# A third stack copied by VectorE, and sums, roundings and arctanh chains in another order, in a fused tower on eight cores

### What does this kernel compute?

```python
h = _L0_tok_ref(x, ...)                       # state-space kernel: h[16, 256, 512]
h = _layernorm(h + _L0_attn_ref(h, ...))      # pre-norm attention, 16 heads of 32, rotary, softmax
h = _layernorm(h + _L0_ffn_ref(h, ...))       # silu(x W1) * (x W2), then W3, hidden 2048

def _ternary_quant(w):                        # for each of the three matrices
    s = jnp.mean(jnp.abs(w))
    return jnp.round(jnp.tanh(w / (s + EPS))) * jnp.arctanh(s)
```

### Which lines change?

VectorE copies stack 6 as well as 3 and 7. ScalarE scales x of channel 1 (`x_out`) after two of the second matrix's four sums; it squashes two quarters of the third matrix before channel 1's first exponentials, one after them and the last before the last ones. VectorE rounds the first matrix's last quarter behind the opening's stacks, the second matrix's quarters in channel 0 (the last between stacks 3 and 6 instead of among channel 1's row maxima), and the third's in channel 1. Channel 1's row maxima come behind the last context of channel 0. GpSimd runs the second series and the third arctanh's start and first halving before channel 0's inverse deviation, and the second halving before the two powers. In tile 0 VectorE normalises behind the second product and ScalarE squares x behind the third silu.

```diff
@@ -758,7 +758,7 @@
 
         PAIRS = [slice(0, 2), slice(2, 4)]
         RING0, CTX0 = 4, 6
-        STACKS, STACKS_OF_DVE = 8, (3, 7)
+        STACKS, STACKS_OF_DVE = 8, (3, 6, 7)
         STACKS_OF_ACT = tuple(i for i in range(STACKS) if i not in STACKS_OF_DVE)
 
         a_const = sem("a_const")
@@ -793,9 +793,9 @@
         def stack_out_done(eng, c, i):
 
             if i in STACKS_OF_DVE:
-                eng.wait_ge(a_tout7, 2 * (c + 1) + STACKS_OF_DVE.index(i) + 1)
+                eng.wait_ge(a_tout7, len(STACKS_OF_DVE) * (c + 1) + STACKS_OF_DVE.index(i) + 1)
             else:
-                eng.wait_ge(a_tout, 6 * (c + 1) + STACKS_OF_ACT.index(i) + 1)
+                eng.wait_ge(a_tout, len(STACKS_OF_ACT) * (c + 1) + STACKS_OF_ACT.index(i) + 1)
 
         def values_in_sbuf(eng, c):
 
@@ -889,18 +889,17 @@
                 if c == 1:
                     for _ in range(Arctanh.HALVINGS - 1):
                         front.arctanh.halve(pool, second)
+                    front.arctanh.series(pool, second)
+                    front.arctanh.start(pool, third)
+                    front.arctanh.halve(pool, third)
                 if prev:
                     norm.inverse_deviation(pool, c - 1)
                 if c == 1:
                     for t in range(TT):
                         front.first_gains(pool, t, t)
-                if c == 1:
-                    front.arctanh.series(pool, second)
+                    front.arctanh.halve(pool, third)
                     front.power(pool, 0)
                     front.power(pool, 1)
-                    front.arctanh.start(pool, third)
-                    for _ in range(Arctanh.HALVINGS - 1):
-                        front.arctanh.halve(pool, third)
                 if not direct(c):
                     for g in range(4):
                         sum_keys(g)
@@ -1011,6 +1010,8 @@
                     if j >= 2:
                         pe.wait_ge(a_red, 8 * c + j - 1)
                     else:
+                        if j == 0:
+                            stack_out_done(pe, c - 1, STACKS_OF_ACT[-1])
                         stack_out_done(pe, c - 1, 6 + j)
                     q0 = (j % 2) * P
                     for h in range(4):
@@ -1170,16 +1171,21 @@
                                        scale=SCALE).then_inc(a_exp, 1)
 
                 if c == 0:
-                    for i in range(weights.QUARTERS):
+                    for i in range(2):
                         weights.sum_abs(act, 1, i)
                     x_out(Ring(-1), 0)
+                    for i in range(2, weights.QUARTERS):
+                        weights.sum_abs(act, 1, i)
                     for i in range(weights.QUARTERS):
                         weights.squash(act, 1, i)
                 if nxt:
                     high(c, 0)
+                if c == 1:
+                    weights.squash(act, 2, 0)
+                    weights.squash(act, 2, 1)
                 exps(0)
                 if c == 1:
-                    weights.squash(act, 2, 0)
+                    weights.squash(act, 2, 2)
                 if nxt:
                     high_again(0)
                 exps(1)
@@ -1192,12 +1198,10 @@
                         front.sum_squares(act, 0, t, t)
                 exps(2)
                 if c == 1:
-                    weights.squash(act, 2, 1)
+                    weights.squash(act, 2, 3)
                 if nxt:
                     high_again(1)
                 exps(3)
-                if c == 1:
-                    weights.squash(act, 2, 2)
                 if nxt:
                     for i in STACKS_OF_ACT:
                         stack_out(c, i)
@@ -1275,10 +1279,11 @@
                 rotate(dve, r, 1, a_rope[1], 0)
                 stack_out(-1, 3)
                 low_parts(dve, -1, 1)
-                weights.round(dve, 0, 3)
                 for t in range(TT):
                     values_out(t)
+                stack_out(-1, 6)
                 stack_out(-1, 7)
+                weights.round(dve, 0, 3)
 
             def channel(c, nxt, prev):
                 r = Ring(c)
@@ -1294,14 +1299,12 @@
                     bank, s, m = r.of("O", t)
                     norm.residual(dve, c - 1, t, bank, ring_full[s], ring_free[s], m + 1)
 
+                if prev:
+                    context_out(c - 1, 3)
                 for j in range(8):
                     row_max(j)
-                    if prev and j == 0:
-                        context_out(c - 1, 3)
                     if prev and j == 1:
                         values_from_ring(Ring(c - 1), c - 1, 1)
-                    if prev and j == 2:
-                        weights.round(dve, 1, 3)
                     if c == 1 and j == 6:
                         weights.invert(dve, 2)
                     if prev and j == 4:
@@ -1312,31 +1315,31 @@
                         qk_out(r, j // 2 - 1)
                     if c == 0 and j == 3:
                         weights.invert(dve, 1)
+                if c == 0:
+                    weights.round(dve, 1, 0)
                 dve.wait_ge(a_mT, c + 1)
                 dve.tensor_copy(mrow[KM:KM + HEADS, :], bank16(CTX0 + 1)[KM:KM + HEADS, 0:S]).then_inc(a_m1, 1)
                 dve.wait_ge(a_m1, c + 1)
                 dve.tensor_copy(QT[KM:KM + HEADS, :, :], mrow[KM:KM + HEADS, :].unsqueeze(1).to_broadcast([HEADS, HEADS, S])).then_inc(a_mrow, 1)
                 if nxt:
                     qk_out(r, 2)
+                    weights.round(dve, 1, 1)
                     qk_out(r, 3)
                     dve.wait_ge(a_rope[0], 4 * (c + 2))
                     rotate(dve, r, 1, a_rope[1], c + 1)
-                if c == 0:
-                    weights.round(dve, 1, 0)
+                    weights.round(dve, 1, 2)
                 if prev:
                     residual(1)
                     norm.statistics(dve, c - 1)
                     norm.normalise(dve, c - 1)
+                    weights.round(dve, 2, 0)
+                    weights.round(dve, 2, 1)
                 context_out(c, 0)
                 if nxt:
                     low_parts(dve, c, 1)
-                if c == 0:
-                    weights.round(dve, 1, 1)
                 if c == 1:
                     front.largest(dve, 0)
                 context_out(c, 1)
-                if c == 0:
-                    weights.round(dve, 1, 2)
                 if c == 1:
                     front.largest(dve, 1)
                 context_out(c, 2)
@@ -1345,16 +1348,17 @@
                         front.scales(dve, t, t)
                         front.factor(dve, t)
                 if c == 1:
-                    weights.round(dve, 2, 0)
+                    weights.round(dve, 2, 2)
                 if nxt:
                     stack_out(c, 3)
+                    weights.round(dve, 1, 3)
                     values_from_ring(r, c, 0)
+                    stack_out(c, 6)
                     stack_out(c, 7)
                 else:
                     context_out(c, 3)
                 if c == 1:
-                    weights.round(dve, 2, 1)
-                    weights.round(dve, 2, 2)
+                    weights.round(dve, 2, 3)
                     front.quantise_second(dve, 1)
 
             front.dve_start(dve)
@@ -1832,10 +1836,10 @@
                     quantise_hidden(T - 1)
                 silu(1)
                 square(T, 0)
+                silu(2)
                 if T == 0:
 
                     front.sum_squares(act, c + 1, t, T + 2)
-                silu(2)
                 if not ahead:
 
                     square(T, 1)
@@ -1856,8 +1860,6 @@
                     front.inputs_out(act, T + 1, 1 - t)
                 square(T, 2)
                 square(T, 3)
-                if T == 0:
-                    weights.squash(act, 2, weights.QUARTERS - 1)
 
             run(tile)(act)
             quantise_hidden(2 * B - 1)
@@ -1912,16 +1914,13 @@
                         norm.residual(dve, B - 1, i, *last)
                     norm.statistics(dve, B - 1)
                 value(0)
-                if T == 0:
-                    norm.normalise(dve, B - 1)
                 if back == 2:
                     residual(c - 1, t, T - 2)
-                if T == 1:
-
-                    weights.round(dve, 2, weights.QUARTERS - 1)
                 if ahead and T:
                     front.largest(dve, T + 1)
                 value(1)
+                if T == 0:
+                    norm.normalise(dve, B - 1)
                 if ahead and T:
                     front.scales(dve, 1 - t, T + 1)
                     front.factor(dve, 1 - t)
```

### Where does the old version spend its time?

The page is one execution under the profiler, slowest core; times in us unless marked ns, Lnnn a source line. Parts: engine busy times, 40 slices in busy tenths (PEclk is TensorE's granted clock), DMA queues, the critical chain, the costliest instruction groups (busy, mean ns, idle before and its releaser), DMA issues.

```text
span 275.9 us, 5100 instructions; the slowest of 8 cores (270.9 to 275.9 us)
## 1 busy us (share of the span) xinstructions
PE 201.3 (73%) x1972; PEld 102.4 (37%) x1972; DVE 201.7 (73%) x345; ACT 161.9 (59%) x243; POOL 161.6 (59%) x256
## 2 busy tenths in 40 slices
PE   0002065878989972999999980769999398989871
PEld 0001033645534561444446530334444134444430
DVE  4999997999486864264799593465994479698983
ACT  2976358578512797094574920169735299687730
POOL 3768995589088873037668730038587686663600
PEclk9999999559998886688888886566888768899999
DMA  5895980000199140000056309500000000001011
GB/s 143 258 355 215 290 319 4 5 2 5 25 265 293 52 152 0 2 0 0 1 152 186 122 11 198 173 1 2 0 0 2 0 0 1 0 0 40 0 44 70
DMA packets 7654, 23.38 MB, mean 85 GB/s; under 512 B 1600, under 2 KB 1728, under 8 KB 6464
## 3 DMA queue, kind: packets, MB, share of 16 engines
q1 hardware_dynamic: 7632, 23.08, 27.4%
HBM read 19.67 MB, written 1.05 MB: 75 GB/s over the span
## 4 chain that ended last, share of the span: by engine, by line
PE 35%; POOL 17%; DVE 17%; issue 14%; ACT 12%; DMA 4%; POOLq 0%; DVEq 0%; ACTq 0%
PE ps L930 16%; DMA slot<-L_ffn_w 3%; PE ps L1778 3%; PE ps L962 3%; PE ps L437 2%; ACT w L147 2%; PE ps L1063 2%; PE ps L1084 2%; PE ps L1018 2%; ACT w L454 1%; DVE w L686 1%; POOL f_u3b L1733 1%; DVE ps L683 1%; PE ps L232 1%; ACT va L454 1%
## 5 line engine op out<-in xcount | busy, mean ns | idle before, releaser
L930 PE MATMUL ps<-wi,xT 128*128 128x512 f32 x80 | 45.4, 718 | 5.1 <-ACT xT L1128 5.1
L1789 PE MATMUL ps<-w,wi 128*128 128x512 f16 x128 | 34.0, 426 | 4.7 <-DVE f_vb L1909 4.6
L169 ACT ACTIVATE slot<-slot,w_inv 128x2048 f32<-128x2048 f32 x12 | 23.7, 2001 | 8.0 <-DVE w_inv L165 8.0
L1289 DVE TENSOR_REDUCE mneg<-ps 128x4 f16<-128x1024 f32 x16 | 19.0, 1216 | 11.6 <-PE ps L1018 11.6
L930 PEld LDWEIGHTS ps<-wi,xT 128*128 128x128 f32 x80 | 17.2, 228 | 23.9 <-issue 18.2
L1733 POOL TENSOR_TENSOR f_u3b<-f_vb,wi 128x512 f32<-128x512 f32 x15 | 19.2, 1288 | 10.8 <-ACT f_q3b L1808 6.2
L1169 ACT ACTIVATE PT<-ps 128x1024 f32<-128x1024 f32 x16 | 15.5, 1023 | 12.6 <-PE ps L1084 12.6
L1789 PEld LDWEIGHTS ps<-w,wi 128*128 128x128 f16 x128 | 13.2, 106 | 24.0 <-issue 11.7
L408 PE MATMUL ps<-va,mats 128*128 128x256 f32 x16 | 7.5, 580 | 16.6 <-DVE va L654 16.6
L437 PE MATMUL ps<-w 128*32 128x32 f32 x512 | 12.1, 217 | 8.0 <-POOL first_of_third L581 4.8
L1256 DVE RECIPROCAL cf<-ps 128x256 f32<-128x256 f32 x8 | 14.0, 1751 | 3.9 <-PE ps L1068 3.9
(11 more groups left out here) (259 smaller groups left out, 573.1 us busy)
## 6 DMA issues: line engine op xcount, KB each, us to landing
slot<-L_ffn_w SPq DMA_DIRECT2D x12, 1024.0 KB, 7.6
wi<-L_attn_W_in SPq DMA_DIRECT2D x4, 768.0 KB, 9.5
f_re<-w SPq DMA_DIRECT2D x4, 288.0 KB, 3.0
f_im<-w SPq DMA_DIRECT2D x4, 288.0 KB, 3.4
wo<-L_attn_W_out SPq DMA_DIRECT2D x1, 1024.0 KB, 7.7
wi<-L_ffn_g SPq DMA_DIRECT2D x1, 1024.0 KB, 12.2
out<-X SPq DMA_DIRECT2D x4, 256.0 KB, 2.0
small<-s4d_c SPq DMA_DIRECT2D x1, 512.0 KB, 4.3
```

The source lines that it names most:

```text
L169: act.activation(self.piece(i), self.piece(i), ACT.Tanh, scale=self.inv[:, w:w + 1]).then_inc(self.squashed, 1)
L930: ins = pe.matmul(ps[:, bank, :], xT[:, k, tok], wi[:, k, cols], start=(k == 0), stop=(k == KD - 1))
L1289: dve.tensor_reduce(mneg[:, j % 2, 4 * (j // 2):4 * (j // 2) + 4], ps[:, PAIRS[j % 2], :].rearrange("p b (h k) -> p (b h) k", h=2), AX.X, ...
L1789: ins = pe.matmul(ps[:, 2 * i + j % 2, :], qT[:, t, i, k, :], wT[:, k, 512 * j:512 * j + 512], start=(k == 0), stop=(k == KD - 1))
```

### How long did it take before?

| | us |
|---|---|
| time before, median of 2 runs (276.47 to 277.29) | 276.88 |
| the profiled execution: its own time | 278.05 |
| its span on the slowest core (cores: 270.9 to 275.9) | 275.9 |
| busy PE / VectorE (DVE) / ScalarE (ACT) / GpSimd (POOL) | 201.3 / 201.7 / 161.9 / 161.6 |

### What was expected?

Three short waits that end late while TensorE stands still were taken to bind; 3.5 + 9 + 2 + 5 = 19.5 us off 276.9 us gives 257.4 us. Expected 257.5 us, range 250 to 267.

### Faster or slower?

Run time went down by 6.9%.

| | before | after |
|---|---|---|
| median, us | 277.26 (276.47 to 278.51, 10 runs) | 258.96 (257.22 to 259.49, 11 runs) |
| after to before | | 0.9313, 95% interval 0.9273 to 0.9353 |
| span of the slowest core, us | 275.9 | 257.2 (cores 254.7 to 257.2) |
| busy PE / DVE / ACT / POOL, us | 201.3 / 201.7 / 161.9 / 161.6 | 200.1 / 204.8 / 160.5 / 165.3 |

The account below looks back on a forecast made before the run.

Parts of the forecast that it names:

- First wait: Channel 0: TensorE waits 5.11 us for x of channel 1, scaled behind four sums; scaling it sooner gains 3.5 us.
- 1 us taken back: Channel 0: the first matrix's fourth rounding and the last load come some 4 us later, which costs 1 us.
- Third stack on VectorE: Copying the third stack on VectorE (0.69 us) instead of ScalarE (1.02 us) only trades idle time for idle time.
- Second wait: Channel 1's row maxima: a late rounding delays a load and holds TensorE 7.86 us; rounding some 10 us sooner gains 9 us.
- A clock that stays near 0.8 behind it: Behind channel 1's row maxima: granted clock near 0.8 instead of 0.53 to 0.6, gaining 2 us more.
- Third wait: Feed-forward start: GpSimd's third arctanh precedes the inverse deviation, TensorE waits 4.56 us; reordering gains 5 us, VectorE returning some.
- way to no gain: The later load moves the wait for sums into channel 0 and TensorE's clock is 0.6 to 0.7 throughout: 275 us.

Follow-up runs that it names:

- three of the moves alone: Kernel before with x of channel 1 scaled behind two sums, second matrix's last rounding behind stack 3, GpSimd's arctanh order and tile 0's normalisation moved: 261.33 us (0.9386).

### Why was the prediction right: three waits removed, and where its steps missed?

The main cause: a 1 MB load of the third matrix had been waiting for one 1.2 us rounding that VectorE did among channel 1's row maxima; ScalarE's last sum, TensorE's sum over partitions and, behind it in TensorE's order, the last scores waited for that load. With this rounding alone moved ahead the kernel before went from 276.86 to 268.85 us; with it alone put back the changed kernel went from 258.96 to 265.8 us, and TensorE stood still 7.72 us there again. The forecast had this wait and two lesser ones removed, and with each of the other two put back the kernel took 5.6 and 3.1 us more, so the mechanism is right. The total, 257.5 us forecast and 258.96 us measured, came this near in part by luck. Point by point:

- **First wait, 3.5 us forecast (3.8 us for two sums, a better clock perhaps, 1 us taken back for a later load).** With the scaling put back behind all four sums the kernel took 264.51 us, 5.6 us more. In the trace TensorE gained 4.7 us to the start of the projection that needs this x: 0.9 us is the third stack's (next point), and 3.8 us is the two sums, the same 3.8 us that the kernel with three of the moves alone gained there (16.8 to 13.1 us). In the projection it gained 0.8 us more (5.76 us instead of 6.53 us), on the slowest cores; on the others it takes 5.6 to 6.5 us before and 4.5 to 5.8 us after. What was mis-sized is the 1 us taken back: the later load held ScalarE 0.74 us and TensorE not at all, as the projection (to 110.4 us) was still running when the fourth sum ended at 109.2 us.
- **Third stack on VectorE, "trades idle time for idle time", 0 us.** This step failed. The first scores of channel 0 had to wait for the last stack, and two engines copying side by side finish sooner than one behind another: the scores start 0.9 us earlier. It is read in the wait of one TensorE row for ScalarE, 1.35 us with the stack on ScalarE and 0.44 us with it on VectorE; the stack wasn't run by itself.
- **Second wait, 9 us.** TensorE's stretch from channel 1's first scores to its seventh fell from 19.3 to 9.6 us: 9.6 us, on the slowest cores. On the others it had taken 15.6 to 18.9 us, and in the kernel's time the rounding is worth 6.8 us (put back) to 8.0 us (moved alone). VectorE's row maxima and TensorE then set the pace, as forecast; the seventh scores came at 159.4 us instead of 174.3 us.
- **A clock that stays near 0.8 behind it, 2 us.** Mis-sized. The stretches of 10 us from 160 and 170 us have a clock of 0.69 and 0.72 in the changed kernel. TensorE no longer idles 8 us there, but it still stands still 0.72 and 1.65 us around the transposed maxima and 0.29 us before the second scores, and products behind them run slow: 16 products of one kind take 1.94 us at 169.1 us and 1.26 us at 173.9 us. From the seventh scores to the first feed-forward product 1.3 us were gained, not 2.
- **Third wait, 5 us, of which VectorE gives some back.** From the first product to the first hidden transposes TensorE gained 5.4 us. With GpSimd's arctanh order and VectorE's normalisation put back the kernel took 262.05 us, 3.1 us more, and 4.4 us of that stretch came back. In the whole change 0.7 us of the 5.4 goes with the squash and ScalarE's order in this tile, which the forecast had counted here: with three of the moves alone, and these two left as they were, the stretch took 16.8 us instead of 16.1 us. The loss later was real, but not VectorE's: TensorE's waits in the last tiles didn't grow, its products ran at a lower clock (next point).
- **What the sum left out: 2.7 us at the end.** The forecast had no term for it. The clock falls from 1.00 to 0.81 near 82.5 us of the trace, ahead of everything that was changed, and rises to 1.00 some 160 us later, near 242 us, in both kernels, so the further a kernel has got by then, the more of its last tiles has run at 0.81. The last tile's 32 products took 8.57 us instead of 7.07 us. The forecast's way to no gain had a lower clock all through; what came is a rise that doesn't move with the work. It isn't bought by idle time in the first tile either, since the run that brought this back kept 8.58 us for the last tile's products.

Up to the first hidden transposes the trace gained 22.0 us, 2.5 us more than the forecast's sum of 19.5 us, and behind them it lost 2.7 us, for which the sum had no term. The two nearly cancel, and this is the luck in the total. What the third stack, the context ahead of the maxima, the squashes and the other roundings are worth together is 2.6 us, by the kernel with three of the moves alone at 261.33 us beside 258.74 us.

The waits of this case agree with what the Trainium skill advises in “Perfetto Trace Analysis”, section “Optimization Strategies”: when the matmul engine idles behind others, work on the engines that hold up the critical path. Here it was enough to move that engine's instructions: VectorE is busier than before (204.8 against 201.7 us) and the kernel 18.3 us faster.

### What carries over to other kernels?

Look for short instructions that release a load, and place them by when the load must land, not by where their engine seems free: 1.2 us in the wrong place cost 7 to 8 us here. Where an engine runs in program order, a step that nobody needs yet (a sum, a chain of one-column operations) belongs behind the one that TensorE waits for, even if total work stays the same. Work out the time of each stretch from TensorE's rows before adding the gains, and do not take the clock of one stretch into another: here the clock rose at a moment that the gains didn't move, so work brought ahead of it ran slower.

### What did the runs show of the hardware that had not been expected?

**A clock that rises some 160 us behind its fall, whatever runs then.** On core 6 the granted clock rose from 0.81 to 1.00 between 240 and 243 us in the kernel before, in the changed one and in the one with GpSimd's order and tile 0's normalisation put back, which stood at different work then; in the first and the last of these TensorE had been busy without a gap in the 3 us ahead of it. It had fallen between 82 and 83 us in all three. The stretches around the fall, core 6 of the kernel before:

```profile
80.00:82.00 2.00, 2.00 (x6) 0.95 (x5) 1.96 (x4) 0.00 (x0) 1.92 (x2) 1.00 1.07 408
82.00:83.00 1.00, 1.00 (x3) 0.41 (x2) 0.92 (x6) 0.57 (x2) 0.40 (x1) 0.93 1.06 401
83.00:85.00 2.00, 2.00 (x5) 0.89 (x4) 1.97 (x4) 1.61 (x4) 1.87 (x2) 0.81 1.11 283
```

In the changed kernel cores 2 and 3 had the fall and the rise some 11 us sooner, both of them. Core 2:

```profile
71.00:74.00 3.00, 3.00 (x133) 1.90 (x132) 1.13 (x2) 0.78 (x2) 0.00 (x0) 0.84 0.05 11
...
228.00:231.00 3.00, 3.00 (x13) 1.30 (x12) 2.31 (x7) 2.04 (x5) 1.53 (x3) 0.81 0.17 64
231.00:234.00 3.00, 3.00 (x16) 1.33 (x14) 1.85 (x8) 1.59 (x2) 0.35 (x1) 1.00 0.00 0
```

**VectorE and GpSimd slowing each other.** In the changed kernel two roundings of the third matrix run beside GpSimd's gains:

```profile
169.96 2.30 DVE L176 TENSOR_SCALAR first_of_third<-slot 128x2048 f16<-128x2048 f32 x1
...
172.37 2.10 DVE L176 TENSOR_SCALAR slot<-slot 128x2048 f16<-128x2048 f32 x1
```

```profile
169.74 3.65 POOL L1430 TENSOR_TENSOR wi<-X,wi 128x512 f32<-128x512 f32 x2 [0.73 <-DVE X L1604]
173.35 3.51 POOL L1430 TENSOR_TENSOR qs<-X,wi 128x512 f32<-128x512 f32 x2
```

The same gains in the kernel before:

```profile
184.86 2.69 POOL L1426 TENSOR_TENSOR wi<-X,wi 128x512 f32<-128x512 f32 x2 [0.73 <-DVE X L1600]
187.50 2.50 POOL L1426 TENSOR_TENSOR qs<-X,wi 128x512 f32<-128x512 f32 x2
```

VectorE was idle there from 185.2 to 188.8 us, and a rounding takes 1.21 or 1.22 us at its shortest: the overlap costs about 1 us on each side for each pair. It cost the kernel nothing that can be seen, as TensorE was the busy engine in that stretch. The Trainium skill, “SBUF — State Buffer”, section “Summary: rules for kernel authors”, has one of the two engines blocked while the other runs, for VectorE operations in a two-port mode, or with two SBUF inputs while GpSimd reads SBUF. The trace agrees in that both are stretched: the two roundings and the two pairs of gains take 7.1 us together, where 2.4 us and 5.2 us one behind the other would be 7.6 us. No run here separated them.
